# Transformer layer with ternary-weight feed-forward: shorter rounding chains, attention product two tiles behind, wider weight chunks

## The edit

Four edits. `floor_chain` in the second layernorm makes two corrections in place of three, and in the quantisation after GELU one in place of two. `wquant` moves `w2` in chunks of 2048 columns where it moved 1024 (`w1` has 1024 columns and keeps its chunks); ScalarE scales the chunk in place, and rounding and storing stay in pieces of 1024. The attention loop has three exponential buffers, its product with V follows two steps behind, and ScalarE waits for the product of three steps before.

```diff
-        ew = [carve(50944, 128, 1024), carve(52992, 128, 1024)]
+        ew = [carve(50944, 128, 1024), carve(52992, 128, 1024),
+              carve(56576, 128, 1024)]
...
-        wchunk = carve(512, 128, 1024, F32)
+        wchunk = carve(512, 128, 2048, F32)
...
         def wquant(w_src, w_dst, nrows, ncols, scol):
+            CW = 2048 if ncols % 2048 == 0 else 1024
             nch = nrows // 128
-            ncc = ncols // 1024
+            ncc = ncols // CW
...
-                    ld = r.dma("sync", "dS", wchunk,
-                               w_src[128 * ch:128 * (ch + 1), 1024 * cc:1024 * (cc + 1)])
+                    ld = r.dma("sync", "dS", wchunk[:, 0:CW],
+                               w_src[128 * ch:128 * (ch + 1), CW * cc:CW * (cc + 1)])
...
-                    E("scalar", lambda S: S.activation(
-                        out=qst_t[:], in_=wchunk, func=AF.Identity,
+                    E("scalar", lambda S, CW=CW: S.activation(
+                        out=wchunk[:, 0:CW], in_=wchunk[:, 0:CW], func=AF.Identity,
                         bias=halfc[:], scale=rscol[:]))
...
-                    floor_chain(qst_t[:], qst_t[:], 1)
...
+                    for sub in range(CW // 1024):
+                        ssl = slice(1024 * sub, 1024 * (sub + 1))
+                        floor_chain(wchunk[:, ssl], qst_t[:], 1)
...
-            floor_chain(qst_t[:], qst_o[:], 3)
+            floor_chain(qst_t[:], qst_o[:], 2)
...
-                    for kt in range(NT + 1):
+                    for kt in range(NT + 2):
...
-                            ewg = ew[j]
+                            ewg = ew[kt % 3]
                             r.wait("scalar", "T", tv_s)
-                            if (qg, kt - 2) in vv_hist:
-                                r.wait("scalar", "T", pv_hist[(qg, kt - 2)])
+                            if (qg, kt - 3) in pv_hist if 'pv_hist' in dir() else False:
+                                r.wait("scalar", "T", pv_hist[(qg, kt - 3)])
...
-                        if kt >= 1:
-                            pkt = kt - 1
-                            ewp = ew[pkt % 2]
+                        if kt >= 2:
+                            pkt = kt - 2
+                            ewp = ew[pkt % 3]
...
-                    floor_chain(qst_t[:], hqbuf[:, csl], 2)
+                    floor_chain(qst_t[:], hqbuf[:, csl], 1)
```

More of the change, by code:

```diff
@@ L392, in wquant @@
                 for cc in range(ncc):
-                    ld = r.dma("sync", "dS", wchunk,
-                               w_src[128 * ch:128 * (ch + 1), 1024 * cc:1024 * (cc + 1)])
+                    ld = r.dma("sync", "dS", wchunk[:, 0:CW],
+                               w_src[128 * ch:128 * (ch + 1), CW * cc:CW * (cc + 1)])
                     r.wait("vector", "dS", ld)
-                    E("vector", lambda V: V.reduce_sum(
-                        stc["tmp"][:], wchunk, axis=mybir.AxisListType.X,
+                    E("vector", lambda V, CW=CW: V.reduce_sum(
+                        stc["tmp"][:], wchunk[:, 0:CW], axis=mybir.AxisListType.X,
                         apply_absolute_value=True))
@@ L455, in wquant @@
                     r.wait("vector", "S", sc)
-                    floor_chain(qst_t[:], qst_t[:], 1)
[L457 to L466, removed]
+                    for sub in range(CW // 1024):
+                        ssl = slice(1024 * sub, 1024 * (sub + 1))
+                        floor_chain(wchunk[:, ssl], qst_t[:], 1)
+                        VD()
+                        E("vector", lambda V: V.scalar_tensor_tensor(
+                            out=qst_o[:], in0=qst_t[:], scalar=-1.0, in1=ones_big,
+                            op0=ALU.max, op1=ALU.min))
+                        vv = r.inc("vector", "V")
+                        r.wait("sync", "V", vv)
+                        sv = r.dma("sync", "dS",
+                                   w_dst[128 * ch:128 * (ch + 1),
+                                         CW * cc + 1024 * sub:CW * cc + 1024 * (sub + 1)],
+                                   qst_o[:])
+                        r.wait("vector", "dS", sv)
                     r.wait("scalar", "dS", sv)
```

## The program it belongs to

```python
def _quant_weight(w):
    s = jnp.clip(jnp.mean(jnp.abs(w)), EPS, None)
    return jnp.clip(jnp.round(w / s), -1.0, 1.0) * s
def _quant_act(x):
    scale = 127.0 / jnp.clip(jnp.max(jnp.abs(x), axis=-1, keepdims=True), EPS, None)
    return jnp.clip(jnp.round(x * scale), -128.0, 127.0) / scale
def _bitlinear(x, w):
    return jnp.einsum('bsi,oi->bso', _quant_act(x), _quant_weight(w))
def _attn(inputs, Wq, Wk, Wv, Wo, rel_emb):      # 16 heads of 64, S = 2048, D = 1024
    q, k, v = (split_heads(inputs @ W) for W in (Wq, Wk, Wv))
    scores = jnp.einsum('bnqd,bnkd->bnqk', q, k) + position_bias
    hidden = jnp.einsum('bnqk,bnkd->bnqd', softmax(scores), v)
    return merge_heads(hidden) @ Wo
x = L0_attn_inputs                                # 16 x 2048 x 1024, float32
x = x + _attn(layernorm(x), Wq, Wk, Wv, Wo, rel_emb)
h = gelu(_bitlinear(layernorm(x), w1))            # w1: 4096 x 1024
x = x + _bitlinear(h, w2)                         # w2: 1024 x 4096
```

## Baseline

| what | value |
|---|---|
| median of 3 runs | 11388.45 us (11377.76 to 11407.13) |
| profiled execution: its own time, its span on the slowest core | 11389.47 us, 11387.9 us |
| spans of the 8 cores | 11352.0 to 11387.9 us |
| granted TensorE clock of the slowest core, mean | 0.693 |
| busy over the span: TensorE matmuls | 3179.3 us (28%) |
| VectorE | 3666.4 us (32%) |
| ScalarE | 2341.1 us (21%) |
| GpSimd | 78.7 us (1%) |

### One profiled run, no edit

How to read it: one execution, slowest core, us unless ns; L and a number is a source line. 1 busy time by engine, 2 the same in 40 slices (tenths; PEclk the granted TensorE clock), 3 DMA queues, 4 the chain that set the end, 5 groups by cost and what they waited for, 6 DMA issues and landing times.

```text
span 11387.9 us, 49632 instructions; the slowest of 8 cores (11352.0 to 11387.9 us)
## 1 busy us (share of the span) xinstructions
PE 3179.3 (28%) x10656; PEld 956.9 (8%) x10656; DVE 3666.4 (32%) x4048; ACT 2341.1 (21%) x3513; POOL 78.7 (1%) x164
## 2 busy tenths in 40 slices
PE   0000002455445400022214414455444100222125
PEld 0000000111111100010101101111111000001012
DVE  0343440111111136367760110111111265577710
ACT  0000010345445200011110003445443000111100
POOL 0000000000000000000000000000000000000000
PEclk9999998666666655566657756666666555666568
DMA  3212112100000130200003221000001301100032
GB/s 71 78 54 78 53 55 55 32 15 11 11 22 11 53 97 25 55 13 19 15 26 81 72 57 37 15 18 11 11 22 37 107 25 36 33 19 15 15 80 71
DMA packets 648093, 459.39 MB, mean 40 GB/s; under 512 B 528374, under 2 KB 561272, under 8 KB 643704
## 3 DMA queue, kind: packets, MB, share of 16 engines
q1 hardware_dynamic: 639096, 447.55, 13.9%
q0 software_dynamic: 8704, 8.66, 0.5%
HBM read 209.23 MB, written 143.79 MB: 31 GB/s over the span
## 4 chain that ended last, share of the span: by engine, by line
DVE 28%; DMA 19%; PE 16%; ACT 13%; SPq 9%; issue 7%; ACTq 5%; DVEq 5%; PEldq 0%; PEld 0%; POOL 0%; POOLq 0%
SPq L103 8%; DVE qst_b L286 4%; ACTq L92 4%; ACT AR L725 4%; PE PS L989 4%; DMA ARF<-w_in 4%; DVEq L272 3%; DVE qst_u L294 2%; DVE qst_c L281 2%; PE PS L650 2%; DVE qst_u L305 2%; DVE qst_b L301 2%; DVE qst_u L298 2%; PE PS L757 2%; PE PS L709 2%
## 5 line engine op out<-in xcount | busy, mean ns | idle before, releaser
L915 PE MATMUL PS<-AR 128*128 128x512 bf16 x2016 | 511.3, 421 | 3174.3 <-DMA AR<-xq_dram 1717.3
L741 DVE TENSOR_TENSOR AR<-AR 128x512 bf16<-128x512 bf16 x352 | 149.7, 425 | 3221.6 <-ACTq L92 3221.6
L725 ACT ACTIVATE AR<-PS,bcol_sb 128x512 bf16<-128x512 f32 x1024 | 703.8, 687 | 483.2 <-PE PS L714 371.5
L731 ACT ACTIVATE AR<-PS,bcol_sb 128x512 bf16<-128x512 f32 x1024 | 696.8, 680 | 0.0
L989 PE MATMUL PS<-AR 128*128 128x512 bf16 x1984 | 459.0, 391 | 809.3 <-DMA AR<-hq_dram 748.1
L757 PE MATMUL PS<-AR 128*65 128x512 bf16 x1024 | 502.7, 491 | 591.3 <-ACTq L92 306.1
L709 PE MATMUL PS<-AR 64*128 64x512 bf16 x1024 | 497.7, 498 | 138.6 <-ACTq L92 138.6
L286 DVE SCALAR_TENSOR_TENSOR qst_b<-qst_c,qst_t 128x1024 f32<-128x1024 int32 x416 | 509.8, 1225 | 31.7 <-issue 0.9
L764 PE MATMUL PS<-AR 128*65 128x512 bf16 x1024 | 510.1, 498 | 0.0
L281 DVE SCALAR_TENSOR_TENSOR qst_c<-qst_t 128x1024 int32<-128x1024 f32 x224 | 274.3, 1225 | 721.4 <-ACTq L92 721.4
L915 PEld LDWEIGHTS PS<-AR 128*128 128x128 bf16 x2016 | 211.7, 106 | 3474.4 <-issue 3285.0
(11 more groups left out here) (117 smaller groups left out, 4196.3 us busy)
## 6 DMA issues: line engine op xcount, KB each, us to landing
ARF<-w_in SPq DMA_DIRECT2D x128, 512.0 KB
xtile<-x_in SPq DMA_DIRECT2D x64, 512.0 KB
hq_dram<-AR SPq DMA_DIRECT2D x32, 1024.0 KB
AR<-g_dram SPq DMA_DIRECT2D x32, 992.0 KB
x_dram<-x1t SPq DMA_DIRECT2D x32, 512.0 KB
xtile<-x_dram SPq DMA_DIRECT2D x32, 512.0 KB
xtile<-x_dram SPq DMA_DIRECT2D x64, 256.0 KB
y_out<-qst_t SPq DMA_DIRECT2D x64, 256.0 KB
```

What stands on the lines that cost most here:

```text
L725: S.activation(out=ewg[:, 0:512], in_=PS[:, 1024 * j:1024 * j + 512], func=AF.Exp, bias=bcol_sb[:, bq + 2 * hp:bq + 2 * hp + 1], scale=1.0),
L731: S.activation(out=ewg[:, 512:1024], in_=PS[:, 1024 * j + 512:1024 * (j + 1)], func=AF.Exp, bias=bcol_sb[:, bq + 2 * hp + 1:bq + 2 * hp + ...
L915: E("tensor", lambda T, tt=tt, dc=dc, hg=hg: T.matmul(ps[hg], xqT[dc][:, 128 * tt:128 * (tt + 1)], w1qT[dc][:, 512 * hg:512 * (hg + 1)], s ...
```

## On the chip

Run time went down by 10.0%.

The changed kernel takes 10255.22 us (median of 8 runs, 10244.63 to 10265.03) against 11394.85 us for the kernel before in the same comparison: a ratio of 0.8998, 95% interval 0.8989 to 0.9008. The profiled execution of the changed kernel took 10257.63 us, with a span of 10256.1 us on its slowest core.

What follows compares the result with a forecast made beforehand. The prediction took the kernel, where the change acts, to be bound by serial chains between engines, not a full engine. Rounding 832, attention 145 and weights 65 sum to 1042 us: 11388 - 1042 = about 10345 us, range 10260 to 10430.

Steps and rivals of the forecast that it cites:

- main term: Second layernorm and quantisation after GELU: 160 fewer rounding corrections of 5.20 us each, 832 us, all on the path.
- Rounding: Second layernorm (32 tiles) and after GELU (128 chunks): one correction of 5.20 us less each, 832 us in all.
- The slack of TensorE in the first product: First product: TensorE keeps about 51.5 - 20.8 = 30 us of slack per tile, so nothing new takes over.
- Attention: Attention loop near the diagonal: 352 steps fall from 2.08 to 1.6-1.7 us, saving about 145 us, between 50 and 220.
- The mechanism in attention: Attention near the diagonal: the product with V waits for VectorE and holds up the next scores; steps take 2.08 us.
- Weights: Loads of w2: 32 pairs become single loads, each saving 0 to 3.8 us, taken as 2, or about 65 us.
- Stages without an edit: Parts of the kernel the change leaves alone: the forecast's sum has no term for them.
- The forecast's way to a slower kernel: TensorE's granted clock falls from 0.693 to 0.5 everywhere: matmuls grow up to 1227 us, time about 11570 us; slower 0.01.

## Review

### Why the forecast had the direction and the main term right and the total 90 us too high

The main cause of the 1140 us is the shorter rounding. Rounding is a serial chain of VectorE operations, between a scaling on ScalarE and a store or the next scaling, and no other engine's work hides it. Shortening it alone brought 849 us (ratio 0.9253), three quarters of the gain.

- **Rounding: 832 us forecast (160 corrections of 5.20 us each, all on the path), 834 us found** in the profile of the changed kernel's second layernorm and first product. Each chunk went from 13.04 to 7.84 us. Counting operations and multiplying by their start-to-start distance came within 2 us, because no other engine's work on the path lay beside them. The Trainium skill, in "VectorE: DVE Perf Modes", section "The TRN2 errata", gives (N + 151) / 0.96 ns for a float32 tensor_tensor add; as an estimate that is 1224 ns for N = 1024. This trace agrees: the subtraction of line L294, also a float32 tensor_tensor, takes 1225 ns.
- **The slack of TensorE in the first product: about 30 us per tile forecast, 31.28 us found** in one tile and 29.1 us on average over 30. The shorter chain met no new limit.
- **Attention: 145 us forecast, 194 us found by the profile (188 us with this edit alone). This is the step that failed, in size.** The forecast said that the 352 steps near the diagonal, where VectorE multiplies in the position bias, would come from 2.08 to 1.6 or 1.7 us; it gave no reason for stopping there and gave all other steps nothing. They come to 1.52 us, the same as all others: ScalarE sets the pace, with two exponentials and a hand-over of 0.25 us. The steps that had been held up, two behind such a tile, are 320, and the mean interval between their exponentials fell from 2.03 to 1.52 us, which is 163 us; the other 640 intervals fell from 1.55 to 1.53 us, another 16 us; the remaining 15 us lie between the groups of steps and outside the loop. With the 1.52 us that steps away from the diagonal already took, the forecast's own count would have given 352 x 0.56 = 197 us, close to 194 in part by luck, as the parts just listed differ from it.
- **The mechanism in attention was right.** A product with V that waits for VectorE's multiplication also holds the scores behind it in TensorE's queue: in the kernel before, such a product waited 0.91 us, and the exponentials then 1.22 us for the scores behind it. With the third buffer alone the time was unchanged (ratio 1.0001); with the product two steps behind and only two buffers the kernel gained 138 us; with both it gained 188 us. The Trainium skill, in "Perfetto Trace Analysis", section "Optimization Strategy", says that the same gap repeating on an engine that should be saturated can mean too few buffers. In this case the repeated gap of 1.22 us in front of the exponentials was not that at first: the queue order had to change before a buffer counted.
- **Weights: 65 us forecast, 84 us found in the two passes over w2** (93 us, give or take 20, with this edit alone). The forecast took 2 us per merged pair of loads. Of waiting alone it was 2.31 us in the first pass, and with the merged sum and hand-over 43.4 / 16 = 2.7 us there and 40.4 / 16 = 2.5 us in the second.
- **Stages without an edit: 0 forecast, about 20 us found.** The weights outside the passes over w2 (7 us) and the rest (14 us) differ between the two profiled executions. With the rounding alone shortened, the stage of the weights, which that run leaves as it was, took 16 us less, and attention 12 us more. The kernel with the third buffer alone, which changes nothing measurable, has profiled spans of 11343.9 to 11389.5 us over its cores, so differences of this size between two profiles have no cause shown here.
- **The forecast's way to a slower kernel, a TensorE clock down to 0.5 (11570 us), did not come.** The mean granted clock rose from 0.693 to 0.724 on the slowest cores. In attention the rise (0.67 to 0.73) appears with the attention edit alone and not with the rounding alone (0.66).

Of the 90 us, attention makes 49, the passes over w2 19, and the stages without an edit about 20. Attention and the weights both came out inside the bounds that the forecast gave them (50 to 220 us, and 0 to 3.8 us a pair, or 122 us). But the range of the total reached only 85 us below the forecast, less than the 75 and 57 us that these two terms could add; their errors fell to the same side, and it was too narrow by 5 us.

### What to carry to other kernels

Price a serial chain by counting what leaves it, at its start-to-start distance; where no other engine's work lies beside it the sum can come out close (here 832 us against 834). When an in-order engine stalls on a late operand, ask first what stands behind it in the queue: issue that work earlier, and only then add the buffer that the longer distance needs. Forecast the new step time as the time of the next limit read from steps that already run at it (here 1.52 us, in the steps away from the diagonal), and not with a margin for which no row gives a price. And make the range of a sum wide enough for its rough terms to err to the same side.

### What was not expected of the hardware

- The steps ran at 1.52 us whether a matmul took 0.38 or 0.60 us. At the low clock (0.60 us a matmul) TensorE had no room left: its scores started 1.53 to 1.54 us apart without idle time, and it kept pace with ScalarE only through scores made ahead.
- The granted clock in attention went up, from 0.67 to 0.73, when the same matmuls were packed into 102 us less. Why it rose was not tried.
- Twice the bytes in one load cost 1.4 times the wait (5.39 against 3.85 us), so, as an estimate from a straight line through these two, more than half of the wait for a load of 512 KB (2.31 of 3.85 us) does not grow with its size.
